# Scores before turned scores, two steps earlier, with the normalisation behind two maxima, in a channel attention block

### What does this kernel compute?

```python
    def _L0_xattn_ref(x, source, ...):
        q = conv1(x, to_q_w, to_q_b)
        k = conv1(source, to_k_w, to_k_b)
        k = jnp.einsum('bdm,mk->bdk', k, proj_k)
        v = k                                        # the same projection
        scores = jnp.einsum('bdhn,bdhk->bhnk', qh, kh) / DH ** 0.5
        prob = jax.nn.softmax(scores, axis=-1)
        msg = jnp.einsum('bhnk,bdhk->bdhn', prob, vh).reshape(b, D, N)
        msg = conv1(msg, merge_w, merge_b)
        h = conv1(jnp.concatenate([x, msg], axis=1), mlp_w1, mlp_b1)
        h = jax.nn.relu(batch_norm(h))
        return conv1(h, mlp_w2, mlp_b2)
    x = x + _L0_xattn_ref(_layernorm(x), ctx_4096, ...)
```

### What does the change do?

In TensorE's stream of a slot, the score of a step is issued before the turned score of the step, and the scores begin in step 2 and not in step 4 (LAG), so the slot has 18 steps and not 20; the two output matmuls of the MLP move from steps 16 and 17 to steps 14 and 15. In VectorE's stream, the normalisation of the last batch and the layernorm statistics that stood at the head of the slot now follow the maxima of tiles 0 and 1; in the first slot it is the moments of batches 3 to 7 that move so. The low part of the queries (`dve_queries`) moves from behind tile 1 to behind tile 3.

```diff
-    HL, J, LAG, DEPTH = 4, 16, 4, 12
+    HL, J, LAG, DEPTH = 4, 16, 2, 12
...
                 for j in range(J + LAG):
+                    if j >= LAG and next_scores:
+                        pe_scores(pe, b + 1, 1 - p, j - LAG)
                     if j < J:
                         pe_turned(pe, b, p, j)
-                    if j >= LAG and next_scores:
-                        pe_scores(pe, b + 1, 1 - p, j - LAG)
...
-                    elif j in (16, 17) and tail:
-                        pe_mlp_out(pe, b - 1, j - 16)
+                    elif j in (14, 15) and tail:
+                        pe_mlp_out(pe, b - 1, j - 14)
...
             def slot(b, p):
-                fe.late_waits(dve, b, res_done)
-                if has_before(b, 1):
-                    dve_normalise(dve, b - 1)
-                else:
-                    dve_moments(dve, 3, NB)
-                fe.late_stats(b, p)
                 for j in range(J):
                     if has_after(b, 1):
                         dve_max(dve, b + 1, j)
-                    if has_after(b, 2) and j == 1:
+                    if j == 1:
+                        fe.late_waits(dve, b, res_done)
+                        if has_before(b, 1):
+                            dve_normalise(dve, b - 1)
+                        else:
+                            dve_moments(dve, 3, NB)
+                        fe.late_stats(b, p)
+                    if has_after(b, 2) and j == 3:
                         dve_queries(dve, b + 2)
```

### Where does the old version spend its time?

How to read it: one execution, slowest core, us unless ns; L and a number is a source line. 1 busy time by engine, 2 the same in 40 slices (tenths; PEclk the granted TensorE clock), 3 DMA queues, 4 the chain that set the end, 5 groups by cost and what they waited for, 6 DMA issues and landing times. The chain is left out here.

```text
span 1023.7 us, 13011 instructions
## 1 busy us (share of the span) xinstructions
PE 900.9 (88%) x4180; PEld 575.7 (56%) x4180; DVE 584.8 (57%) x1000; ACT 337.7 (33%) x556; POOL 234.7 (23%) x330
## 2 busy tenths in 40 slices
PE   7968999998579999989999987957899998699778
PEld 4633444443368888878866455426666764255534
DVE  1576777664578998845650073643466577345542
ACT  1345666664232223233321244001223343221211
POOL 2234455530212121112200010021111111023141
PEclk7788999999689999999997998988999999889789
DMA  6384444400222322243244000002321111000001
GB/s 179 104 300 148 155 155 157 158 23 1 88 83 85 120 82 82 82 144 103 82 187 188 0 1 1 1 21 62 103 56 51 42 41 32 0 1 0 1 11 72
DMA packets 36658, 81.99 MB, mean 80 GB/s; under 512 B 6850, under 2 KB 16964, under 8 KB 33764
## 3 DMA queue, kind: packets, MB, share of 16 engines
q1 hardware_dynamic: 34000, 78.16, 23.1%
q10 hardware_dynamic: 2612, 3.26, 1.0%
HBM read 65.54 MB, written 2.10 MB: 66 GB/s over the span
## 5 line engine op out<-in xcount | busy, mean ns | idle before, releaser
L825 DVE TENSOR_REDUCE mx<-ps 128x4 f32<-128x512 f32 x128 | 84.5, 686 | 55.8 <-PE ps L669 55.5
L1146 POOL TENSOR_TENSOR RW<-RW,RB 128x1024 f32<-128x1024 f32 (+1 forms) x28 | 53.5, 1910 | 188.7 <-DMA RB<-in_base 188.7
L774 ACT ACTIVATE PT<-ps 128x512 f32<-128x512 f32 x128 | 72.7, 597 | 50.3 <-PE ps L692 49.8
L1176 PE MATMUL ps<-XH,WH 128*128 128x512 f32 x224 | 69.9, 394 | 5.4 <-DVE WLO L1166 5.4
L692 PE MATMUL ps<-Q,KB 128*128 128x512 f32 x128 | 65.9, 537 | 5.3 <-ACT Q L778 3.4
L527 DVE TENSOR_SCALAR xn<-X,mean,rstd 128x512 f32<-128x512 f32 (+1 forms) x48 | 28.3, 600 | 74.1 <-PEq L1359 58.0
L1157 ACT ACTIVATE WH<-RB 128x1024 fp32r<-128x1024 f32 (+1 forms) x28 | 23.7, 846 | 141.5 <-DVE RB L1163 105.9
L1176 PE MATMUL ps<-XLO,WH 128*128 128x512 f32 x224 | 69.5, 391 | 0.0
L1176 PE MATMUL ps<-XH,WLO 128*128 128x512 f32 x224 | 69.5, 391 | 0.0
L518 POOL TENSOR_TENSOR var_eps<-mmv,eps 128x1 f32<-128x1 f32 x48 | 10.5, 220 | 255.6 <-DVE mmv L474 255.6
L669 PE MATMUL ps<-KB,Q 96*128 96x512 f32 x128 | 58.5, 473 | 11.9 <-DVE mx L825 11.8
(11 more groups left out here) (291 smaller groups left out, 1906.2 us busy)
## 6 DMA issues: line engine op xcount, KB each, us to landing
SW<-in_w SPq DMA_DIRECT2D x7, 1536.0 KB, 6.8
SB<-in_base SPq DMA_DIRECT2D x7, 1536.0 KB, 9.8
Q<-QH SPq DMA_DIRECT2D x124, 64.0 KB, 2.0
RW<-in_w SPq DMA_DIRECT2D x14, 512.0 KB, 3.8
RB<-in_base SPq DMA_DIRECT2D x14, 512.0 KB, 4.6
Q<-QL SPq DMA_DIRECT2D x62, 64.0 KB, 2.0
RW<-in_w SPq DMA_DIRECT2D x14, 256.0 KB, 2.9
RB<-in_base SPq DMA_DIRECT2D x14, 256.0 KB, 3.3
```

Of the source, the lines that this page charges most:

```text
L774: nc.scalar.activation(s.PT[:, j % DEPTH, :], ps[:, 2 + j % 2, :], ACT.Exp, scale=SCALE).then_inc(exp_done, 1)
L825: nc.vector.tensor_reduce(s.mx[:, q, g, 0:HL], ps[:, j % 2, :].rearrange("p (h k) -> p h k", h=HL), AX.X, ALU.max).then_inc(s_taken, 1)
L1146: nc.gpsimd.tensor_tensor(part(s.RW, first, p), part(s.RW, first, p), part(s.RB, first, p), ALU.subtract).then_inc(diff_done, 1)
L1176: last = nc.tensor.matmul(ps[:, 4 * p + 2 * m + h, :], w[:, p, m, c * P:(c + 1) * P], x[:, c, 4 * h:4 * h + 4, :].rearrange("p b t -> p (b ...
```

### How long did it take before?

| | |
|---|---|
| median of 3 runs | 1027.15 us (1024.96 to 1027.24) |
| profiled execution, its own time | 1025.49 us |
| span of its trace | 1023.7 us |
| PE busy over the span | 900.9 us (88%) |
| DVE, ACT busy over the span | 584.8 us (57%), 337.7 us (33%) |
| starts of the turn of the maxima (L679), first and last | 50.8 us, 231.6 us |
| PE busy, 62 to 87 us | 16.10 us, granted clock 0.80 |
| PE busy, 87 to 111 us | 23.29 us, granted clock 1.00 |
| PE busy, 111 to 135 us | 22.79 us, granted clock 1.00 |
| PE busy, 135 to 159 us | 22.78 us, granted clock 1.00 |
| waits of L669 for L825, 60 to 290 us | 10.9 us in 10, the longest 7.0 us |

### What did the forecast say?

TensorE was taken to set the pace in the middle slots, busy 23.29 of 24.50 us. About 3.1 us more in each of six slots, 18.6 us, on 1027.2 made about 1046 us, range 1036 to 1058 us.

### Faster or slower?

The edit cost 2.9% of the run time.

The changed kernel takes 1056.53 us (median of 4 runs, 1054.37 to 1057.42), the kernel before 1026.7 us; the ratio is 1.029, with a 95% interval of 1.027 to 1.0311. It is slower by 29.8 us. The profiled execution has a span of 1055.6 us, against 1023.7 us.

The account below looks back on a forecast made before the run.

Parts of the forecast that it names:

- That the message matmul would wait: In step 5 of a middle slot, TensorE waits for the late normalisation; the message matmul's second half comes about 3.8 us later.
- The score of tile 4: In a middle slot, it waits further, for the statistics and maximum 2, 1.3 us more, to about 194.7 us.
- What the earlier scores would give back: In a middle slot, two scores already done (about 0.6 us), the 0.55 us split-maxima wait and some 0.3 us of last waits.
- The clock: In each slot, a TensorE gap of near 4 us could lower its clock for a while; only the range's upper end.
- The end of the slot: In the shorter tail with only scores, paced by VectorE, the 0.55 us wait for the split maxima goes.
- The sum: Over the front block, net about 3.1 us more per slot in the six middle slots, 18.6 us in all.
- the first slot: Where the moments move, the change in time counts as zero, give or take 2 us.

### Why was the prediction right on the direction and short on the size?

The forecast was 1046 us, with 1036 to 1058 us; the kernel took 1056.53 us, 29.8 us more than before and not 19. The main cause of the measured outcome is the place of the normalisation in VectorE's stream: it now ends after TensorE has reached the message matmul, and TensorE, which works in program order, waits. The cost lies in the six middle slots of the attention block, one for each batch, which take 183.5 us and not 145.7 us. With the normalisation alone put back to the head of the slot the kernel took 1032.02 us, and these slots 155.0 us; with VectorE's part of the change alone it took 1078.79 us, and they 187.5 us.

- **That the message matmul would wait: right.** The forecast put its second half 3.8 us later than before. Before, the whole matmul began 4.17 us after the slot's first turned score, and its second half 0.44 us behind that; now the second half begins at 8.18 us, 3.6 us later. TensorE's idle time in it is not one gap of near 4 us but two waits, of 1.38 and 1.42 us. The score of tile 4, which was to wait for a maximum last of all, was forecast 9.3 us after the first turned score and began at 9.37 us; with the clock kept up it did wait for that maximum, 0.49 us, and began at 9.36 us.
- **What the earlier scores would give back: right in part.** The forecast gave back about 1.4 us a slot: 0.6 us for two scores already done, the 0.55 us wait for the split maxima, and 0.3 us of the last waits. The last wait, 0.31 us before, is gone. The wait for the split maxima is not (below), and the 0.6 us were not measured by themselves. With the normalisation at the head of the slot, TensorE's new order gives nothing back: a late slot is 25.8 us and not 24.4 us, since the score of tile 2 then waits 1.12 us for a maximum behind the normalisation, and the wait for the split maxima is 1.43 us.
- **The clock: the term that was mis-sized.** The forecast had it outside the sum, as the upper end of the range, that is at 0 us a slot. It is 2.0 us in a late slot: the granted clock fell to its lower level inside the second wait and stayed there for 6.8 to 6.9 us in each middle slot, for 5.9 to 6.7 us of them with TensorE busy. With the waits filled by repeated matmuls it stayed at 1.00, the message matmul came as late, and the slot was 28.8 us and not 30.8 us. Over the six slots it is 13.2 us. The Trainium skill ("TensorE: Matmul & The Clock Gate", Part 1) says that the clock gate is throttled by default and that activity releases it; the trace agrees, with 0.52 in the 5 us behind the waits and 1.00 where they are filled.
- **The end of the slot: the step that failed.** The forecast credited the 0.55 us wait for the split maxima as gone, since the last maxima come earlier. In the late slots it grew to 1.43 us. GpSimd builds the masked keys once the last turned score is there, and that score now stands only two steps ahead of the last score and not four; so its operations run into the cast of the maxima, which takes 1.08 us and not 0.20 us. With the keys held back until the maxima are split, the cast took 0.20 us and the wait 0.56 us; the six middle slots were 5.3 us shorter, and a late one 0.2 us. The Trainium skill ("SBUF — State Buffer", "SBUF: two separate sides") describes a pair of SBUF ports shared by VectorE and GpSimd as an exclusive lock held for a whole instruction; the trace agrees: the cast ends at 204.33 us, 0.06 us after GpSimd's operations.
- **The sum.** 3.1 us a slot were forecast. The terms that it names, 3.8 and 1.3 us less 1.4 us, make 3.7 us; it comes to 3.1 us only if the message matmul's second half, some 0.5 us inside the 1.3 us, is left out as work that was there before. With 2.0 us for the clock, and 1.43 us for a wait that was to vanish, it comes to 6.5 us; the late slots show 6.4 us. The match is closer than the terms warrant, since the two are not independent: most of what a shorter wait at a late slot's end gave was lost again to the clock. The six middle slots cost 37.8 us in the trace, where 18.6 us were forecast. That alone would make 1026.7 + 37.8, about 1064 us, and lie above the range of 1036 to 1058 us. The total came back into it by the first slot (2.2 us shorter, forecast at zero give or take 2 us), the stretch behind the middle slots (1.4 us shorter) and 2.3 us ahead of the changed code, in the profiled execution. The last two are no effect that anyone forecast: that part is luck.

### What carries over to other kernels?

Before an engine's work is moved behind something else, look up who consumes it and what stands behind that consumer in its program order: here 4.25 us of normalisation had 0.98 us of slack, and gave it up to let two maxima go first, for which TensorE had not waited before and would have waited 1.12 us with the earlier scores. Two waits of 1.4 us in a stretch that had none cost more than their length, so price the clock of the stretch behind a new wait from rows at the lower level, and put it into the sum. Where the distance between two events shrinks (here the last turned score and the last maximum), ask what a third engine starts at the first of them, and whether that still ends before the second.

### What did the runs show of the hardware that was not expected?

- No wait inside the step was longer than 1.42 us, and 0.5 to 0.7 us of matmuls stood between the two, yet the granted clock fell to its lower level inside the second wait in every middle slot, and was 0.52 over the 5 us behind it in a late one. Filling both waits kept it at 1.00. With the normalisation put back, waits of 1.43 and 1.12 us that lay more than 5 us apart left it at 1.00 in five slots; in the sixth, behind a wait of 1.83 us, it was at 0.50 for 3.4 us.
- A VectorE operation whose operands all lie in SBUF can wait for a whole GpSimd operation: the cast of 128x64 elements took 0.20 us alone and 1.08 us where it began together with a GpSimd operation of 1.03 us, and a layernorm of 128x512 took 0.54 us alone and 6.65 us where it began 0.3 us behind the start of one of 6.68 us. The maxima, which read PSUM and write SBUF, stayed at 0.69 us beside GpSimd's keys.
- Time won ahead of the waits need not arrive: with the cast back at 0.20 us a late slot shrank by 0.2 us only. The lower clock lasted 6.8 us as before, but 6.1 us of it and not 4.7 us fell behind the score of tile 4, where TensorE had no wait left to hide it. Where it lasted 3.4 us only, in the first middle slot, 2.0 us arrived.
